# An output product's bias moved from a product of ones to a DVE addition on the residual rows

**Profile.** The page is one execution under the profiler, slowest core; times in us unless marked ns, Lnnn a source line. Parts: engine busy times, 40 slices in busy tenths (PEclk is TensorE's granted clock), DMA queues, the critical chain, the costliest instruction groups (busy, mean ns, idle before and its releaser), DMA issues.

```text
span 1263.1 us, 37912 instructions
## 1 busy us (share of the span) xinstructions
PE 1167.5 (92%) x12272; PEld 964.8 (76%) x12273; DVE 868.8 (69%) x2987; ACT 610.1 (48%) x1255; POOL 437.0 (35%) x354
## 2 busy tenths in 40 slices
PE   7479999999999999993399999999999999999886
PEld 5357777777777777772288888888888888888764
DVE  6768888888888888877355566665566665556553
ACT  4257777777777777751133333333333333333332
POOL 0000005050505050626344544454444454444332
PEclk9679999999999999995599999999999999999998
DMA  8312334333434333211123323323332323322221
GB/s 278 124 40 81 89 89 90 89 91 90 91 93 90 96 89 94 50 43 23 52 44 51 46 43 49 50 46 50 46 46 46 50 47 49 49 43 46 43 33 25
DMA packets 78793, 84.65 MB, mean 67 GB/s; under 512 B 25856, under 2 KB 68928, under 8 KB 78560
## 3 DMA queue, kind: packets, MB, share of 16 engines
q1 hardware_dynamic: 51856, 52.83, 15.4%
q0 software_dynamic: 25024, 28.79, 14.9%
q10 hardware_dynamic: 1808, 1.64, 0.4%
HBM read 52.76 MB, written 30.37 MB: 66 GB/s over the span
## 4 chain that ended last, share of the span: by engine, by line
PE 41%; issue 3%; DMA 3%; DVE 2%; POOL 1%; ACT 1%; POOLq 0%; ACTq 0%; DVEq 0%
PE bY L1258 21%; PE bH L1275 19%; PE bX L1242 2%; DMA out_rows<-y,to_id 2%; DMA x<-xln_rows,from_id 1%; DVE act_hi L1345 1%; DVE y L1357 1%; ACT act_f L1298 1%; DVE act_lo L1346 1%; POOL out_rows L1207 0%; POOL x L1216 0%; POOLq L1131 0%; DVE xT L1339 0%; ACTq L1298 0%; ACT xT L1292 0%
## 5 line engine op out<-in xcount | busy, mean ns | idle before, releaser
L1298 ACT ACTIVATE act_f<-bH,b 128x256 f32<-128x256 f32 (+1 forms) x472 | 190.5, 454 | 393.5 <-PE bH L1275 382.9
L1275 PE MATMUL bH<-xT,w_ffn_hi 128*128 128x256 bf16 (+1 forms) x1888 | 301.1, 266 | 6.2 <-issue 4.3
L885 POOL DMA_INDIRECT table_rows<-entry,slot_i x128 | 146.4, 1144 | 419.3 <-DVE entry L962 210.1
L1207 POOL DMA_INDIRECT out_rows<-y,to_id x109 | 180.5, 1656 | 291.6 <-DVE y L1357 124.9
L1275 PE MATMUL bH<-xT,w_ffn_lo 128*128 128x256 bf16 (+1 forms) x944 | 249.4, 266 | 0.0
L1258 PE MATMUL bY<-w_ffn_hi,act_hi 128*128 x872 | 238.7, 274 | 3.8 <-DVE act_lo L1346 2.6
L1258 PE MATMUL bY<-w_ffn_hi,act_lo 128*128 x872 | 238.3, 273 | 0.0
L1258 PE MATMUL bY<-w_ffn_lo,act_hi 128*128 x872 | 238.3, 273 | 0.0
L1345 DVE CAST act_hi<-act_f 128x512 bf16<-128x512 f32 (+1 forms) x236 | 95.4, 404 | 188.2 <-ACT act_f L1298 187.9
L1275 PEld LDWEIGHTS bH<-xT,w_ffn_hi 128*128 x1888 | 175.1, 98 | 34.4 <-issue 8.9
L1346 DVE TENSOR_TENSOR act_lo<-act_f,act_hi 128x512 bf16<-128x512 f32 (+1 forms) x236 | 153.8, 652 | 8.1
(11 more groups left out here) (212 smaller groups left out, 2000.9 us busy)
## 6 DMA issues: line engine op xcount, KB each, us to landing
w_stage<-in_w_ffn SPq DMA_DIRECT2D x32, 512.0 KB, 7.1
out_rows<-h SPq DMA_DIRECT2D x32, 204.0 KB
xln_rows<-x SPq DMA_DIRECT2D x32, 204.0 KB
h<-in_txt SPq DMA_DIRECT2D x32, 154.0 KB
h_again<-in_txt SPq DMA_DIRECT2D x32, 154.0 KB
pat<-in_patches SPq DMA_DIRECT2D x12, 384.0 KB, 5.4
table_rows<-entry,slot_i POOLq DMA_INDIRECT x128, 2.7
x<-xln_rows,from_id POOLq DMA_INDIRECT x109, 2.8
```

The source lines that it names most:

```text
L885: nc.gpsimd.indirect_dma_start(dram["table"], bass.IndirectOffsetOnAxis(ap=slot_i[0:N, b, i:i + 1], axis=0), entry[0:N, b, i, :], None).th ...
L1207: nc.gpsimd.indirect_dma_start(dram["out"], bass.IndirectOffsetOnAxis(ap=to_id[:, k % 2, h:h + 1], axis=0), y[:, k % 2, h], None, compute_ ...
L1275: mm = nc.tensor.matmul(bH[b][:, f * TILE:f * TILE + P * row_parts(u)], lhs, xT[:, at, p, kc, 0:P * row_parts(u)], start=i == 0, stop=i == ...
L1298: ins = nc.scalar.activation(act_f[:, 2 * b + f, cols], bH[b][:, f * TILE:f * TILE + P * row_parts(u)], ACT.Gelu, bias=m.b1[:, bass.ds(e * ...
```

**Starting point.**

- time, median of 3 runs: 1264.31 us (1262.98 to 1264.96)
- time of the profiled execution: 1264.94 us
- its span in the profile: 1263.1 us
- PE busy: 1167.5 us (92%)
- weight load (PEld) busy: 964.8 us (76%)
- DVE busy: 868.8 us (69%)
- ACT busy: 610.1 us (48%)
- POOL busy: 437.0 us (35%)

**Task.**

```python
h = tok(x, W); h = concatenate([h, txt], axis=1)          # 64 images x 102 rows x 256
h = h + attn(layernorm(h), Wq, Wk, Wv, gq, gk, Wo, bo, ln_w, ln_b)
h = h + ffn(layernorm(h), Wg, W1, b1, W2, b2)             # 8 experts, 2 chosen per row

def attn(x, ...):
    q, k = l2norm(heads(x_norm @ Wq)), l2norm(heads(x_norm @ Wk)); v = heads(x @ Wv)   # 16 heads of 16
    resonance = sigmoid((q k^T - 0.29514) * 15)
    modulation = resonance * gate_q[..., :, None] * gate_k[..., None, :]
    return (modulation @ v) @ Wo + bo
```

**Patch.** The bias is copied once into a tile of its own (`out_bias`), the product of ones is left out of the output product, and DVE adds `out_bias` to the rows of `h_again` ahead of its wait for the product, then adds the sum to the product as before. The rows of biases that are split into three bf16 parts are shorter by 256 columns. `odd_qT` has one buffer in place of two, and ACT waits for all the scores of the image before ahead of writing `qkT` and it.

```diff
-        bias_high = sb("bias_high", [P, BIASES], BF16)
-        bias_mix = sb("bias_mix", [P, BIASES], F32)
+        bias_high = sb("bias_high", [P, GATE_AT], BF16)
+        bias_mix = sb("bias_mix", [P, GATE_AT], F32)
...
             def split_bias_rows():
-                st.do(nc.vector.tensor_copy(bias_high[:], biases[:]))
+                st.mark(nc.vector.tensor_copy(m.out_bias[:], biases[:, OUT_AT:]))
+                st.do(nc.vector.tensor_copy(bias_high[:], biases[:, 0:GATE_AT]))
...
-        odd_qT = sb("odd_qT", [P, PAIR, KC, N], F32)
+        odd_qT = sb("odd_qT", [P, KC, N], F32)
...
-                    nc.tensor.matmul(bV[0:N, :], m.ones[:, 0:N], m.bias_rows[:, OUT_AT:BIASES].unsqueeze(1).to_broadcast([P, PAIR, D]), start=True, stop=False,
-                                     skip_group_check=True)
                     pe.wait_ge(q["c_ready"], 2 * o + 2)
                     for b in range(PAIR):
-                        mm = exact(bV[0:N, b * D:(b + 1) * D], cT, b, m.w_out, slice(0, D), first=False)
+                        mm = exact(bV[0:N, b * D:(b + 1) * D], cT, b, m.w_out, slice(0, D))
...
-                    if late(n, 2):
-                        act.wait_ge(q["score_done"], 4 * n - 4)
+                    if late(n, 1):
+                        act.wait_ge(q["score_done"], 4 * n)
                     nc.scalar.copy(qkT[:, b], qkT_ps)
-                    nc.scalar.activation(odd_qT[:, b], qkT_ps[:, 0:KC], ACT.Copy, scale=m.odd).then_inc(q["qkT_ready"], 1)
+                    nc.scalar.activation(odd_qT[:], qkT_ps[:, 0:KC], ACT.Copy, scale=m.odd).then_inc(q["qkT_ready"], 1)
...
+                    dve.wait_ge(q["h_again_loaded"], 32 * (o + 1))
+                    v.tensor_tensor(h_again[0:N], h_again[0:N], m.out_bias[0:N].unsqueeze(1).to_broadcast([N, PAIR, D]), ALU.add).then_inc(q["biased"], 1)
+                    dve.wait_ge(q["biased"], o + 1)
                     dve.wait_ge(q["wo_done"], o + 1)
-                    dve.wait_ge(q["h_again_loaded"], 32 * (o + 1))
```

More of the change, by code:

```diff
@@ L315, in split_bias_rows @@
             def split_bias_rows():
-                st.do(nc.vector.tensor_copy(bias_high[:], biases[:]))
+                st.mark(nc.vector.tensor_copy(m.out_bias[:], biases[:, OUT_AT:]))
+                st.do(nc.vector.tensor_copy(bias_high[:], biases[:, 0:GATE_AT]))
                 st.mark(nc.vector.tensor_scalar(bias_mix[:], bias_high[:], m.ident_f[:, 0:1], None, ALU.mult))
-                st.do(nc.vector.tensor_tensor(biases[:], biases[:], bias_high[:], ALU.subtract))
-                st.do(nc.vector.tensor_copy(bias_high[:], biases[:]))
+                st.do(nc.vector.tensor_tensor(biases[:, 0:GATE_AT], biases[:, 0:GATE_AT], bias_high[:], ALU.subtract))
+                st.do(nc.vector.tensor_copy(bias_high[:], biases[:, 0:GATE_AT]))
                 st.mark(nc.vector.scalar_tensor_tensor(out=bias_mix[:], in0=bias_high[:], scalar=m.ident_f[:, 1:2], in1=bias_mix[:], op0=ALU.mult, op1=ALU.add))
-                st.do(nc.vector.tensor_tensor(biases[:], biases[:], bias_high[:], ALU.subtract))
-                st.mark(nc.vector.scalar_tensor_tensor(out=m.bias_rows[:], in0=biases[:], scalar=m.ident_f[:, 2:3], in1=bias_mix[:], op0=ALU.mult, op1=ALU.add))
+                st.do(nc.vector.tensor_tensor(biases[:, 0:GATE_AT], biases[:, 0:GATE_AT], bias_high[:], ALU.subtract))
+                st.mark(nc.vector.scalar_tensor_tensor(out=m.bias_rows[:], in0=biases[:, 0:GATE_AT], scalar=m.ident_f[:, 2:3], in1=bias_mix[:], op0=ALU.mult, op1=ALU.add))
             for half in range(2):
@@ L515, in fusion_attention @@
         rank_ps, count_ps = lambda n: bQK1[:, 0:PAIR * n * W], lambda n: bQK1[:, GB * W:(GB + 1) * W]
-        names = """x1_shift_ready x1_ready x1T_done x1T_hi x1T_lo qk_done v_done v_copied sq_ready inv_ready
+        names = """biased x1_shift_ready x1_ready x1T_done x1T_hi x1T_lo qk_done v_done v_copied sq_ready inv_ready
             qn_ready qkT_done qkT_ready score_done sig_ready gate_ready gate_q_ready x2_shift_ready vgate_ready
@@ L650, in scores @@
                                 mm = nc.tensor.matmul(bS[0:N, u, (2 * c + odd) * N:(2 * c + odd + 1) * N], qkT[rows, b, KC + c, :],
-                                                      (odd_qT if odd else qkT)[rows, b, c, :], start=True, stop=True)
+                                                      odd_qT[rows, c, :] if odd else qkT[rows, b, c, :], start=True, stop=True)
                                 if c == KC - 1 and odd:
@@ L1402, in __init__ @@
         self.w_gate = sb("w_gate", [P, KC, E], F32)
-        self.bias_rows = sb("bias_rows", [P, BIASES], BF16)
+        self.bias_rows = sb("bias_rows", [P, GATE_AT], BF16)
+        self.out_bias = sb("out_bias", [P, D], F32)
         self.b1 = sb("b1", [P, E * FC], F32)
```

**Predicted.** PE was taken to bound the attention stage, its matmuls running without a gap. 7.0 us for the product, less 3 for DVE's delay, plus 0.5 for the split, gave some 4.5 us: 1259.8 us, between 1256.5 and 1263.5.

**Outcome.** The kernel now needs 0.66% less time.

The changed kernel takes 1256.11 us (median of six runs, 1255.16 to 1258.48), the kernel before 1264.63 us in the six runs beside them (1262.98 to 1266.79). The ratio is 0.9934, with a 95% interval of 0.992 to 0.9947: 6.7 to 10.1 us less, 8.5 us by the medians. The profiled execution of the changed kernel took 1258.48 us, with a span of 1256.7 us. That was the longest of its runs, so differences of spans are smaller here than differences of medians.

What follows compares the result with a forecast made beforehand.

Steps and rivals of the forecast that it cites:

- the price of the product: Attention stage, PE: one product of ones less in each of 32 slots, 0.22 us each by step, 7.0 us off.
- what DVE's addition gives back: Attention stage: DVE's added 0.69 us plus about 0.1 us delays the residual's sum; 3 to 4 us given back.
- 6 to 8 slots without margin: Attention stage: 6 slots where PE already waits for q, plus a few like them, pass 0.4 to 0.7 us to PE.
- the row of 1.0 us in 6 slots: Attention-stage waits: read as PE already waiting for normalised q in 6 slots, by up to 0.2 us, DVE having routing's work.
- the mean wait, 0.62 us: DVE's mean wait in the attention stage, 18.7/30, taken as room for the addition; 0.32 us in one slot.
- the forecast's way to a slower kernel: Attention stage: DVE without margin in most slots behind a delayed one; 0.5 us in 20, 1267.3 us; slower: 0.07.
- the shorter split of the biases into bf16 parts: Ahead of the attention stage: may give up to 1 us; counted as 0.5 us.
- the single buffer for the odd heads' queries: Attention stage: costs nothing, since PE has done one image's scores before it turns the next.

**Why the prediction was wrong.**

The forecast was 1259.8 us, 4.5 us less than before. Its way was right; the size was not, and the time, 1256.11 us, fell just under its range.

**Main cause.** PE sets the time of the attention stage (it was busy for 457.7 of the 458 us from 92 to 550 us before), and a product of 512 columns, which added the bias, left it in each of 32 slots. The slot went from 15.45 to 15.24 us, and the stretch from the first output product to that of the last pair but one, 30 slots, from 465.17 to 459.44 us. With the product alone put back into the changed kernel the stretch was 465.40 us again: 5.7 to 6.0 us belong to the product. So of the 8.5 us between the medians some 6 are the product's; most of the other 2 are granted clock, as the last paragraphs of this section show.

**Right, but for some 0.6 us: the price of the product.** The forecast took the step to the next matmul, 0.22 us, and not the listed 0.38 us: 7.0 us in 32 slots. The ordinary slots show 0.21 to 0.22 us. In the six slots of the stretch in which routing gives rows their places only about 0.15 us of the 0.22 us arrived (15.46 to 15.31 us in most), with DVE's addition or without.

**Wrong: what DVE's addition gives back.** This is the step that failed. DVE adds the bias to the residual's rows while it waits for PE's output product. The forecast let the residual's sum come 0.4 to 0.7 us late against PE, gave that delay to 6 to 8 slots without margin, and took 3 us of its 3 to 4 us off the gain. With the addition left out the stretch was 459.20 us, against 459.44 us: it costs 0.24 us. Slots without margin do exist. With the addition behind DVE's wait instead of in it, the sum came 0.8 us later behind the start of the output product than in the kernel before (2.73 against 1.93 us), the stretch went to 465.40 us and the time to 1263.45 us, all of the gain lost, and PE stopped for 0.7 to 0.8 us in each slot that places rows. (In the kernel before PE had not stopped for q at all: the row of 1.0 us in 6 slots from which the forecast took these slots is a wait of PE's weight loads.) But the delay was mis-sized just there: the forecast used the mean wait, 0.62 us, and that of one ordinary slot, 0.32 us. In a slot that places rows, PE has the ranks' products to do first (0.49 us in the slot below), and DVE waited longer before:

```profile
187.45 0.69 DVE L1039 TENSOR_TENSOR h<-bV,h_again 102x512 f32<-102x512 f32 x1 [0.77 <-PE bV L609]
```

and in the same slot after:

```profile
184.82 0.68 DVE L1034 TENSOR_TENSOR h_again<-h_again,out_bias 102x512 f32<-102x512 f32 x1
185.55 0.69 DVE L1040 TENSOR_TENSOR h<-bV,h_again 102x512 f32<-102x512 f32 x1
```

The output product began at 185.52 us before and at 183.51 us after, so the sum starts 2.04 us behind it, against 1.93 us: 0.11 us late, not 0.4 to 0.7. Even this is not the addition's. Without it DVE waits in that slot, and the sum starts 2.05 us behind the product (184.08 us):

```profile
186.13 0.69 DVE L1038 TENSOR_TENSOR h<-bV,h_again 102x512 f32<-102x512 f32 x1 [0.65 <-issue]
```

So the addition, 0.73 us long, fits whole into the wait, in the slots that could not have paid for it. Elsewhere the sum does come 0.31 us late, and PE does not pay: the slots ahead of these six take 15.73 us with the addition and without. Nor did the forecast's way to a slower kernel, no margin in most slots, come about: the ordinary slots kept 15.24 us even with the sum 0.8 us late.

**Wrong, and small: the shorter split of the biases into bf16 parts, ahead of the attention stage.** The forecast gave it 0.5 us. Alone it measured a ratio of 0.9996 (0.9985 to 1.0007), and DVE only waited longer behind it.

**Right: the single buffer for the odd heads' queries costs nothing.** Alone it measured a ratio of 1.0 (0.9983 to 1.0017).

**Not in the forecast: some 2 us outside the 30 slots.** Medians fell by 8.5 us. The product explains 6.0 us in 30 slots and, if the two others gave 0.22 us each, 6.4 us (an estimate). With that and nothing given back the time would be 1258.2 us, inside the forecast's range; the rest took it below. In the profiles most of the rest of the lead at the end of the attention stage is granted clock. These rows have one stretch each: its length, PE's busy time, the granted clock, the DMA's share and rate. They begin 0.7 to 0.9 us behind the start of one and the same transposes of q and k (555.34 us before, 549.14 us after). Before:

```profile
556.00:564.00 8.00, 6.89 (x65) 0.79 0.03 6
```

after:

```profile
550.00:558.00 8.00, 7.10 (x108) 1.00 0.16 34
```

PE had stood idle for 0.92 us ahead of the scores there, in both. Before, it was then granted 1.2 GHz in a part of the 8 us, and the output product took 3.46 us (558.18 to 561.64); after, 2.4 GHz throughout, and 1.89 us. That is 1.57 us for the same eight matmuls. But the kernel before with only its split of biases shortened, which has the product of ones and no addition, showed the higher clock there too, with the transposes at the same 555.34 us and the output product at the same 558.18 us:

```profile
556.00:564.00 8.00, 6.89 (x106) 1.00 0.14 29
```

So in these profiles neither the product's absence nor the addition decides it. Another 0.7 us stand ahead of the first output product (93.01 us before, 92.30 us after), where the granted clock from 70 to 92 us was 0.69 before and 0.79 after. In the expert stage the two profiled runs differ the other way: 634.22 us before, 635.76 us after, from its first transpose to its last down product. Single runs of the unchanged kernel lie between 1258.96 and 1267.35 us. The Trainium skill, "TensorE: Matmul & The Clock Gate", section "What's actually happening", says that how many matmuls run at the lower clock at a kernel's start varies from run to run of one kernel; the rows here, from a later stage, agree in kind.

Over all the runs the granted clock accounts for most of the 2 us. Each run has its mean granted clock on record, and these are the median times by that clock, in us, with the number of runs in brackets (the kernel before as it ran beside the experiments):

| granted clock | before | changed | product put back | product and full split put back |
|---|---|---|---|---|
| 0.957 to 0.960 | 1265.17 (25) | 1258.48 (1) | 1264.40 (2) | 1265.10 (3) |
| 0.961 to 0.963 | 1263.66 (20) | 1256.93 (3) | 1262.27 (4) | 1261.72 (5) |
| 0.964 to 0.967 | 1259.77 (7) | 1255.26 (2) | 1260.31 (6) | 1260.60 (4) |

At a like clock the changed kernel is 4.5 to 6.7 us faster, about what the product explains. With the product put back the medians had been 2.7 us under before (ratio 0.998, 0.9969 to 0.9991; with the full split as well 0.9993, 0.9978 to 1.0009); at a like clock they lie from 1.9 us under it to 0.8 us over it. What stays open is whether the change also moves the odds of the clock. The four kernels with DVE's addition were granted 0.9624 in the mean (42 runs), the four without it 0.9610 (79 runs), which is worth about 1 us (an estimate: a straight line through the 52 runs of the kernel before falls by 0.64 us for each 0.001). This grouping was made after the runs, and no run changed the clock alone; neither the short split nor the one buffer moved the time by itself.

**What to carry to other kernels.**

Take the price of a matmul on a full PE from the step to the next start, not from its listed length. When work is put into another engine's wait, read that wait in the slots that have no margin, not its mean: here DVE's addition of the bias was almost free in its wait for PE's product and cost all of the gain, 6.0 us, when it stood right behind that wait. For a difference of less than 1%, compare a stretch in which the granted clock does not change, since the same kernel's runs spread over 8 us, or compare runs with a like granted clock.

**What the runs showed that was not expected.**

- The same eight matmuls, at the same 558.18 us of the span and behind the same idle time of 0.92 us, were over in 1.82 us in one profile (the next scores start at 560.00 us) and in 3.46 us in another, by the clock granted.
- A weight load that waits does not stop PE at once: with the addition behind the wait, loads waited for q 26 times, 10.4 us in all, PE itself 12 times, 5.3 us, and the ordinary slots kept their 15.24 us.
